# A small vision tower on one core: the state-space stage by quarters, tail values in one wide product, and idle products of TensorE

### Which function is being tuned?

```python
h = tok(x)                       # 2x2 conv, then single-head attention over 144 tokens
h = h + lru(layernorm(h))        # linear recurrence with complex decay, per channel
h = h + ffn(layernorm(h))
return h

def lru(x):                      # state-space stage
    b = x.astype(complex64) @ B_norm.T
    s = associative_scan(a_j * a_i, a_j * b_i + b_j)   # along the tokens
    return (s @ C.T).real

def ffn(x):
    h = rmsnorm(x, ln1_w)
    q, k, v = h @ wq.T, h @ wk.T, h @ wv.T             # 4 query heads, 2 key/value heads of 16
    q, k = rope(q), rope(k)
    x = x + attention(q, k, v, causal=True) @ wo.T     # the second attention
    flat = rmsnorm(x, ln2_w)
    ...                                                # top 2 of 8 experts, gated MLP
```

### Which lines change?

- State-space stage: the loops over quarters are broken into functions of one quarter (`scanned`, `turned_back`, `joined`, `centred`, `square`, `var`, `statistics`, `queries`, `keys`, `unrotated`, `rotated`), whose bodies are those of the loops of before, and each engine calls them in a written-out order. `states_out(h)` holds the two output products of quarter `h`.
- TensorE gets idle products, whose results nobody reads: 14 ahead of the first output product and three times 2 between the first quarters' products, with 288 columns each.
- Tail values: the third kind's values were 8 products into 32 partitions each, of 32 columns; they are now 2 into 128 partitions, of 128 columns, for all heads, and VectorE copies out the valid 32-partition blocks in four small copies beside one wide one. The values of the 16 last tokens lie in tiles `va` of their own, zero below row 16, so that a full 128-row product may be used; ScalarE copies the two transposes out at once.
- The tiles for the router's weights are 40 instead of 72 columns wide, and their transposes as well. GpSimd clears two more tiles at the start.

```diff
-        wtok = both("wtok", [TC, NT, 72])
+        wtok = both("wtok", [TC, NT, 40])
+        va = both("va", [128, PAIRS, 128])
...
-        on = [t[:, 2, 0:2 * S] for t in t4]
+        on = [t[:, 2, 0:2 * S].rearrange("q (r s) -> q r s", r=2) for t in t4]
...
+                def statistics(h):
+                    log(1, 2, h, rms, 2, 1 + EPS_RMS)
+                    log(1, 1, h, rstd, 0, 1.0)
+                    root(2, h, rms)
+                    root(1, h, rstd)
+
+                square(1, 0)
+                statistics(0)
+                square(1, 1)
+                statistics(1)
+                square(1, 2)
+                statistics(2)
+                square(1, 3)
+                statistics(3)
+
                 def values_out(st):
                     act.wait_ge(s_v2.sem, s_v2.at(r, 1, st))
                     A(vt[st][:, 0:PAIRS, :].rearrange("q i e -> q (i e)"), PS[:, 4 * st, :], ACT.Copy)
-                    A(vt[st][0:QB, PAIRS:, :].rearrange("q i e -> q (i e)"), PS[0:QB, 4 * st + 1, :],
-                      ACT.Copy).then_inc(s_v2e.sem, 1)
+                    A(va[st][0:QB, :, :].rearrange("q i e -> q (i e)"), PS[0:QB, 4 * st + 1, :], ACT.Copy).then_inc(s_v2e.sem, 1)
...
-                        A(pt[st][:, 0:QA], b[:, 0:QA], ACT.Copy)
-                        A(pt[st][0:QB, QA:2 * QA], b[0:QB, QA:2 * QA], ACT.Copy).then_inc(s_pt2.sem, 1)
+                        A(pt[st][:, 0:2 * QA], b[:, 0:2 * QA], ACT.Copy).then_inc(s_pt2.sem, 1)
...
+                unrotated(0)
+                unrotated(1)
+                unrotated(2)
+                unrotated(3)
+                rotated(0, 0)
+                rotated(1, 0)
+                rotated(0, 1)
+                rotated(1, 1)
+                rotated(0, 2)
+                rotated(1, 2)
+                rotated(0, 3)
+                rotated(1, 3)
...
+                scanned(0)
+                turned_back(0)
+                scanned(1)
+                turned_back(1)
+                joined(0)
+                scanned(2)
+                joined(1)
+                turned_back(2)
                 normed(0)
-                for n, h in TURNS:
-                    if n == 0 and h < 3:
-                        normed(h + 1)
-                    rotate(n, h)
+                scanned(3)
+                joined(2)
+                turned_back(3)
+                normed(1)
+                joined(3)
+                normed(2)
+                rotate(0, 0)
+                rotate(0, 1)
+                rotate(0, 2)
+                normed(3)
+                rotate(1, 0)
+                rotate(1, 1)
+                rotate(0, 3)
+                rotate(1, 2)
+                rotate(1, 3)
...
-                    V.tensor_copy(on[st], PS[:, 4 * st + 3, 0:2 * S]).then_inc(s_on.sem, 1)
+                    b = PS[:, 4 * st + 3]
+                    V.tensor_copy(on[st][:, :, 0:QA], b[:, 0:2 * QA].rearrange("q (r s) -> q r s", r=2))
+                    for j in range(2 * NKV):
+                        e, o = slice(HP * j, HP * j + HP), 2 * QA + 2 * QB * j
+                        last = V.tensor_copy(on[st][e, :, QA:S], b[e, o:o + 2 * QB].rearrange("q (r s) -> q r s", r=2))
...
+                def idle_products(h, n):
+                    pe.wait_ge(s_rm.sem, s_rm.half(r, 2, h))
+                    for _ in range(n):
+                        mm(bank(h, 1), avg, piece(xn, h), start=True, stop=True)
...
-                for n, h in TURNS:
-                    if n == 0:
-                        pe.wait_ge(norms[2]["nx"].sem, norms[2]["nx"].half(r, 1, h))
-                        pe.wait_ge(norms[1]["nx"].sem, norms[1]["nx"].half(r, 1, h))
-                        mm(bank(h, 0), wt[:, R_WQ2, :], piece(xr, h), start=True, stop=True)
-                        mm(bank(h, 1), q_rot[:, :], piece(xr, h), start=True, stop=True).then_inc(s_q2.sem, 1)
-                    else:
-                        pe.wait_ge(s_rp[0].sem, s_rp[0].half(r, 1, h))
-                        mm(bank(h, 0), wt[:, R_WK2, :], piece(xr, h), start=True, stop=True)
-                        mm(bank(h, 1), k_rot[:, :], piece(xr, h), start=True, stop=True).then_inc(s_k2.sem, 1)
-                    if (n, h) == (1, 2):
-                        values_in2(0)
+                idle_products(0, 14)
+                states_out(0)
+                idle_products(3, 2)
+                centred(1, h2, 0)
+                idle_products(3, 2)
+                states_out(1)
+                var(1, 0)
+                idle_products(3, 2)
+                centred(1, h2, 1)
+                queries(0)
+                states_out(2)
+                var(1, 1)
+                centred(1, h2, 2)
+                var(1, 2)
+                states_out(3)
+                queries(1)
+                centred(1, h2, 3)
+                queries(2)
+                var(1, 3)
+                keys(0)
+                keys(1)
+                queries(3)
+                keys(2)
+                keys(3)
+                values_in2(0)
                 values_in2(1)
...
-                    b = PS[:, 4 * st + 3, 0:2 * S].rearrange("q (r s) -> q r s", r=2)
+                    b = PS[:, 4 * st + 3]
                     pe.wait_ge(s_pt2.sem, s_pt2.at(r, w + 1))
                     if kind == 0 and i >= 1:
                         pe.wait_ge(s_h3.sem, s_h3.at(r, 2 * (i - 1) + st + 1))
-                    for p in range(2):
+                    if kind < 2:
                         for kv in range(NKV):
-                            e = slice(64 * p + HP * kv, 64 * p + HP * kv + HP)
-                            if kind == p:
-                                last = mm(b[e, :, 0:QA], vt[st][:, i, e], pt[st][:, 2 * QA * kv:2 * QA * (kv + 1)], start=True, stop=True)
-                            elif kind == 2:
-                                o = 2 * QB * (2 * p + kv)
-                                mm(b[e, :, QA:S], vt[st][:, i, e], pt[st][:, o:o + 2 * QB], start=True, stop=False)
-                                last = mm(b[e, :, QA:S], vt[st][0:QB, PAIRS + i, e], pt[st][0:QB, QA + o:QA + o + 2 * QB],
-                                          start=False, stop=True)
+                            e = slice(64 * kind + HP * kv, 64 * kind + HP * kv + HP)
+                            last = mm(b[e, 0:2 * QA], vt[st][:, i, e], pt[st][:, 2 * QA * kv:2 * QA * (kv + 1)], start=True, stop=True)
+                    else:
+                        o = b[:, 2 * QA:3 * QA]
+                        mm(o, vt[st][:, i, :], pt[st][:, 0:QA], start=True, stop=False)
+                        last = mm(o, va[st][:, i, :], pt[st][:, QA:2 * QA], start=False, stop=True)
                     last.then_inc(s_o2.sem, 1)
...
-                        last = mm(PS[:, 4 * st + 3, 2 * S:3 * S], wt[:, k, :], on[st][:, j * S:(j + 1) * S], start=(j == 0),
-                                  stop=(j == 1))
+                        last = mm(PS[:, 4 * st + 3, 0:S], wt[:, k, :], on[st][:, j, :], start=(j == 0), stop=(j == 1))
```

More of the change, by code:

```diff
@@ L258, in vit_tower @@
         s_rp, s_rq = ([Count(f"{n}_{i}", 2) for i in "qk"] for n in ("s_rp", "s_rq"))
-        TURNS = ((0, 0), (0, 1), (1, 0), (0, 2), (1, 1), (0, 3), (1, 2), (1, 3))
         s_kd = Count("s_kd", 6)
@@ L417, in _ @@
             for st in range(2):
+                nc.gpsimd.memset(va[st][:, :, :], 0.0).then_inc(s_pk, 1)
+            for st in range(2):
                 nc.gpsimd.memset(ot[st][:, :, :], 0.0).then_inc(s_out[st], 1)
@@ L461, in _, with unrotated @@
                         nc.gpsimd.tensor_tensor(part(zin[st][:, k], a), part(t[:, i], a), part(t[:, j], a), op).then_inc(s_ra.sem, 1)
-                for h in range(4):
+                def unrotated(h):
                     st, a = h // 2, h % 2
@@ L468, in _, with rotated @@
                         nc.gpsimd.tensor_tensor(part(ab[st][:, k], a), part(t[:, 2 * k], a), part(t[:, 2 * k + 1], a), op).then_inc(s_rc.sem, 1)
-                for n, h in TURNS:
+                def rotated(n, h):
                     st, a = h // 2, h % 2
@@ L530, in _ @@
             act.wait_ge(s_pset, 7)
+            act.wait_ge(s_pk, 4)
             nc.scalar.preload_act_table_set("natural_log_exp_and_others")
@@ L574, in _, with square, log @@
                 attn1_out(2 * U1 - 1)
+                def square(n, h):
+                    s = norms[n]
+                    if n == 3:
+                        act.wait_ge(s_h3.sem, pair_ready(r, h))
+                        A(piece(sq, h), piece(h3, h), ACT.Square).then_inc(s["sq"].sem, 1)
+                    else:
+                        act.wait_ge(s["cen"].sem, s["cen"].half(r, 1, h))
+                        A(piece(sq, h), bank(h, 0), ACT.Square).then_inc(s["sq"].sem, 1)
+                def log(n, m, h, dst, e, scale):
+                    act.wait_ge(norms[n]["var"].sem, norms[n]["var"].half(r, 1, h))
```

(78 more changed lines are left out.)

### Where does the old version spend its time?

The page is one execution under the profiler, slowest core; times in us unless marked ns, Lnnn a source line. Parts: engine busy times, 40 slices in busy tenths (PEclk is TensorE's granted clock), DMA queues, the critical chain, the costliest instruction groups (busy, mean ns, idle before and its releaser), DMA issues.

```text
span 1026.5 us, 16538 instructions
## 1 busy us (share of the span) xinstructions
PE 893.8 (87%) x5662; PEld 627.2 (61%) x5662; DVE 750.7 (73%) x1600; ACT 523.2 (51%) x1662; POOL 222.4 (22%) x255
## 2 busy tenths in 40 slices
PE   3958899899995899899989489989998758998998
PEld 2635357777753545677766254667876535556886
DVE  7776655999668565589965866569995677557987
ACT  4723664544371466554457058654445525665444
POOL 8044101122105400122200630012220233002222
PEclk9978998999896889889998699989998969998999
DMA  5000000000100000000010000000000000000000
GB/s 177 2 1 0 1 1 1 2 1 13 36 2 0 1 1 1 1 1 2 13 35 2 0 1 1 2 1 1 3 12 12 2 0 1 1 1 0 2 12 12
DMA packets 11603, 9.13 MB, mean 9 GB/s; under 512 B 9856, under 2 KB 10112, under 8 KB 11520
## 3 DMA queue, kind: packets, MB, share of 16 engines
q1 hardware_dynamic: 11520, 8.08, 2.8%
HBM read 5.72 MB, written 2.36 MB: 8 GB/s over the span
## 4 chain that ended last, share of the span: by engine, by line
PE 72%; DVE 19%; ACT 5%; issue 2%; POOL 1%; DMA 0%; DVEq 0%
PE PS L1375 9%; PE PS L1362 5%; PE PS L1366 5%; PE PS L1367 4%; PE PS L1363 4%; PE PS L1236 4%; DVE km L854 4%; PE PS L1269 3%; PE PS L1251 3%; DVE km L885 3%; PE PS L1173 3%; PE PS L1282 2%; PE PS L1098 2%; PE PS L1129 2%; PE PS L1272 2%; PE PS L1273 2%
## 5 line engine op out<-in xcount | busy, mean ns | idle before, releaser
L700 ACT ACTIVATE sg<-PS 128x384 f32<-128x384 f32 x264 | 129.3, 491 | 167.7 <-PE PS L1363 162.8
L1037 DVE TENSOR_TENSOR tg<-sg,PS 128x384 f32<-128x384 f32 x264 | 143.4, 548 | 15.7 <-ACT sg L700 11.6
L492 POOL TENSOR_TENSOR km<-tg,km 128x384 f32<-128x384 f32 x88 | 89.1, 1012 | 287.1 <-DVE tg L1037 234.1
L1046 DVE TENSOR_TENSOR km<-tg,km 128x384 f32<-128x384 f32 x176 | 124.4, 707 | 9.3 <-ACT km L694 3.4
L1375 PE MATMUL PS<-km,w2t 128*64 128x192 f32 x1056 | 106.1, 337 | 2.5 <-DVE km L1046 2.5
L641 ACT ACTIVATE t<-PS,ex 128x128 f32<-128x128 f32 x256 | 89.5, 362 | 23.4 <-DVE ex L896 23.4
L1362 PE MATMUL PS<-xs,w1h 128*128 128x384 f32 x264 | 101.4, 384 | 0.0
L1366 PE MATMUL PS<-xs,w3h 128*128 128x384 f32 x264 | 94.9, 359 | 2.5 <-DVE tg L1037 2.5
L1367 PE MATMUL PS<-xs,w3l 128*128 128x384 f32 x264 | 90.9, 344 | 0.0
L1363 PE MATMUL PS<-xs,w1l 128*128 128x384 f32 x264 | 90.7, 344 | 0.0
L1375 PEld LDWEIGHTS PS<-km,w2t 128*64 128x64 f32 x1056 | 68.4, 137 | 31.9 <-issue 21.2
(11 more groups left out here) (199 smaller groups left out, 1952.6 us busy)
## 6 DMA issues: line engine op xcount, KB each, us to landing
img<-in_x_dram SPq DMA_DIRECT2D x8, 288.0 KB, 3.9
out_dram<-ot SPq DMA_DIRECT2D x16, 144.0 KB, 2.3
km<-in_up_dram SPq DMA_DIRECT2D x2, 704.0 KB, 8.2
wt<-in_small_dram SPq DMA_DIRECT2D x1, 704.0 KB, 6.8
cst<-in_consts_dram SPq DMA_DIRECT2D x1, 544.0 KB, 5.5
w2t<-in_down_dram SPq DMA_DIRECT2D x1, 352.0 KB, 8.9
km<-in_small_dram SPq DMA_DIRECT2D x1, 192.0 KB, 5.5
km<-in_experts_dram SPq DMA_DIRECT2D x1, 64.0 KB, 6.5
```

The lines of the kernel that those rows point to most:

```text
L492: nc.gpsimd.tensor_tensor(hh[:, n % HH], tg[:, n % 3], wbs[:, c % 2], ALU.mult).then_inc(s_hp.sem, 1)
L700: A(sg[:, n % 2], PS[:, n % 2, 0:CW], ACT.Silu).then_inc(s_sg.sem, 1)
L1037: V.tensor_tensor(tg[:, n % 3], sg[:, n % 2], PS[:, 2 + n % 2, 0:CW], ALU.mult).then_inc(s_tg.sem, 1)
L1046: V.tensor_tensor(hh[:, n % HH], tg[:, n % 3], wbs[:, c % 2], ALU.mult).then_inc(s_hd.sem, 1)
```

### How long did it take before?

| | before |
|---|---|
| median time | 1025.38 us |
| the profiled execution | 1028.25 us, span 1026.5 us |
| TensorE products busy | 893.8 us (87%) |
| VectorE busy | 750.7 us (73%) |
| ScalarE busy | 523.2 us (51%) |
| GpSimd busy | 222.4 us (22%) |
| mean granted TensorE clock | 0.913 of full speed |
| the chain that ended last | PE 72%, DVE 19%, ACT 5%, issue 2%, POOL 1% |

### Faster or slower?

Run time went down by 4.2%.

The changed kernel takes 982.32 us (median of four runs, 978.01 to 984.26) against 1025.2 us beside it; the ratio is 0.9584, 95% interval 0.9521 to 0.9647: faster by about 4%. The profiled execution took 984.26 us. The ratios given with the experiments leave out every run that lies over 1.5% above the fastest of its kernel: of the seven runs of the kernel before beside them (median 1024.92 us), those at 1007.73, 1009.59 and 1021.19 us remain, so these ratios are closer to 1 than the medians suggest, and the profiled execution of the kernel before (1028.25 us) is by this measure a slow one too. Between the fastest runs of the two kernels, 1007.73 and 978.01 us, lie 29.7 us, not 43.

What follows compares the result with a forecast made beforehand. The prediction took TensorE to set the second attention's pace and VectorE's scans and rotations to fill the state-space stage's first part. Its terms summed as 1025.4 - 24 - 20 = 981 us, range 967 to 998.

Steps and rivals of the forecast that it cites:

- the tail values: Second attention: wide passes save TensorE 0.92 us a tail, 32 times, 29 us in all; 24 us counted.
- the state-space stage: First scan to last rotation: ordering by quarters brings back half of VectorE's 10.4 us idle, 5 us a round, 20 in all.
- the masks of the keys: Masks on VectorE after the state-space stage: they start that much earlier; no separate size given.
- delay little: State-space stage: idle products raise the clock before the first output product but delay little; no size given.
- the five copies on VectorE: Second attention: one 0.46 us copy becomes five, four small at about 0.15 us each; projection and next work's weights wait.
- the narrower transposes: Router weights: their narrower transposes weigh nothing in the time.
- The other side: Scans behind norms cost 4 us a round, copies shrink tail saving to 10: about 1031 us; chance of over 0.5% slower 0.02.

### Why was the prediction right in the time, and where two of its terms were not?

Forecast were 981 us, as 24 us less from the tail values and 20 us less from the state-space stage; measured were 982.32 us, at a ratio of 0.9584. That the total came out so close is luck. The second attention gave about 9 us by its length at full clock, instead of 24; the state-space stage gave 26.8 instead of 20, and the masks of the keys took back 3.0. That is 33 us, which would have made about 992; the fastest runs of the two kernels, 1007.73 and 978.01 us, are 29.7 us apart. The other 11 us between the two profiled spans go with a higher granted clock, in the second attention and in code that hardly changed, which no term forecast.

**The main cause: the state-space stage ordered by quarters.** The stretch from the first scan to the last rotation fell from a mean of 36.45 us to 29.76 us in each of four rounds, 26.8 us of the 44.0 us between the two profiled spans. The forecast had half of VectorE's 10.4 idle microseconds coming back, 5 us a round; the stretch became 6.7 shorter. Of idle time 5.5 us came back (10.4 to 4.9 us), as forecast. The other 1.2 us were in no term: VectorE is busy for 24.9 us instead of 26.1 with as many instructions, mostly because two of the eight scans of a round got shorter. The last one, beside which GpSimd now rests, took 0.73 us instead of 1.28, and the fifth 0.99 instead of 1.34. Four kernels separate order and clock in this stretch: 36.45 us with neither (clock 0.72), 34.33 with idle products alone in the old order (clock 1.00), 31.14 with the order alone (clock 0.79), 29.76 with both (clock 1.00). The order is worth 5.3 us a round without idle products and 4.6 with them; the idle products 2.1 us in the old order, where they were 29 a round, and 1.4 in the new one, where they are 20. That the idle products "delay little" held: the first output product waits 1.77 us more for GpSimd after the last of them. The mechanism was right: what went are above all VectorE's waits for the chain of the last quarters. The Trainium skill, "TensorE: Matmul & The Clock Gate", section "What's actually happening", says that an idle array falls to 1.2 GHz and that work brings 2.4 GHz back; the traces agree, with two passes of 288 columns at 1.33 us behind an idle wait of 8.55 us, and at 0.75 us with idle products ahead.

**Masks.** That the masks of the keys only start earlier missed a cost. They grew from 6.89 to 7.64 us a round, 3.0 us in all, since more of GpSimd's last sums now run beside them: it is busy for 4.58 us there instead of 3.35. In the changed kernel five of the twelve masks of a round run beside it and take 1.05 us on average, and the other seven take 0.48 each.

**The tail values: the step that failed.** The forecast took 29 us off TensorE's path and gave back only 5, for the five copies on VectorE and a ScalarE nearer to its limit. The products did their part: a tail value went from 1.41 to 0.45 us, and with the four small copies left out, so that the tail's outputs were not brought on, a period of the second attention (three kinds of work of both streams, two of them tails) took 11.85 us at full clock instead of 14.02, which over 16 periods is 35 us. ScalarE was busy for 9.47 of these 11.85 us and not the limit. But the copies lie in full between the tail value and what TensorE does next, the projection and the next work's transposes: with them the period is 13.45 us, 1.60 more, for two times 0.78 us of copies. Leaving them out brought the kernel to 957.21 us, 25.1 less. The size of one copy was not the fault (estimated at 0.15 us, measured at 0.19); the fault was the belief that TensorE would have other work while VectorE copied. In the kernel before it had: the narrow products themselves, as VectorE's idle time of 2.71 us ahead of its copy shows, hid VectorE's chain. Once they were short, VectorE's chain set the pace at that point, although VectorE is busy in only 9.8 of 13.45 us. At full clock the stage gave 9 us instead of 24, and 14.4 as the clock was granted; with the narrow tail put back alone the kernel took 998.11 us, 15.8 more.

**What was in no term.** 16 periods, each 0.57 us shorter (14.02 to 13.45), are 9 of the second attention's 14.4 us. The other 5, and the 5.8 us outside the changed stages, go with the granted clock: the one round of before with a clock of 0.99 in this stage took 58.03 us, 2.0 more than 56.00 at 0.98 after, where the others took 60.6 to 60.7 at 0.94. The stretch from the last residual to the next first scan is mostly the expert products; new in it are the narrower transposes and, at its end, the first of the idle products. It lasted 147.99 to 148.42 us at a clock of 0.93 to 0.94 before, and 146.53 to 147.16 at 0.94 after. The kernel before with idle products added took 148.40 us for this stretch at 0.93 and 143.48 at 0.98, in one execution; the changed kernel without idle products took 143.45 to 143.48 at 0.98. So at the same clock the wide and the narrow transposes take the same time, as forecast. The stretch ahead of the first scan took 65.72 us at 0.97 before and 63.89 at 1.00 after. Why the clock was granted differently there is open; it was not predicted, and it is not claimed for the change.

**The other side.** The forecast's way to a slower kernel had both parts: scans held up by norms that wait for TensorE, and copies holding the projection. The first was small (VectorE's waits between the first scan and the last rotation back are 0.71 and 0.46 us, where 4 us a round were feared). The second was real and had the right size: the saving was to shrink to 10 us, and at full clock 9 were left of 35.

### What carries over to other kernels?

When an engine that sets the pace is relieved of small instructions, look at what they hid: follow the results to the next instruction of that same engine, and put every added copy on that path at full price unless the timeline shows other work to fill the time. Whether another engine could take such copies at less cost was not tried here. A stage in which an engine idles at the end of each step can gain from ordering by pieces on all engines at once, here more than from a faster clock (5.3 against 2.1 us a round). When runs scatter by 2%, compare stages at the same granted clock before medians, and do not take a close hit of the total as proof of its terms.

### What did the runs show of the hardware?

- A copy out of PSUM of 32 partitions by 32 elements takes 0.19 us on VectorE, and 128 by 256 only 0.42 us: four small ones cost nearly twice the large one, with a thirty-second of its elements each.
- A mask of the keys (128x512, in and out of SBUF) takes 0.48 us when GpSimd rests: all 28 such masks of the changed kernel. All 20 that run beside a sum of GpSimd take 0.68 to 1.27 us (shortest, median and longest in nanoseconds in the line below). In the kernel before, 12 of 16 masks beside GpSimd took 1.01 to 1.28 us, the other four 0.48.

```profile
L933 DVE TENSOR_SCALAR km<-k,cst x48: 473/478/1274, 93.6 to 822.7; 128x512 f32<-128x512 f32 x48
```

  The Trainium skill, "SBUF — State Buffer", section "Who interferes with whom", says that VectorE and GpSimd share a pair of ports that one instruction holds exclusively, and that such a scaling can contend. The trace agrees in the time: in one round the five masks beside GpSimd took 1.05 us on average and the seven behind them 0.48; that it is the ports, no run here shows.
- A scan of 128x288 on VectorE takes 0.72 to 0.73 us when GpSimd rests. Beside GpSimd's sums 24 of 28 took 0.98 to 1.34 us; the other four, the first scan of each round, took 0.75 us.

```profile
L878 DVE TENSOR_TENSOR_SCAN km<-decay,km x32: 725/1277/1342, 63.9 to 800.4; 128x288 f32<-128x288 f32 x32
```

- Without idle products TensorE's granted clock was 0.50 over the first 13.1 us of the state-space stretch, with 6.87 us of products in them, and 1.00 from about 316 us on, with 14.85 of 18.01 us busy: the kernel's own products brought it back.
- The same stretch of code, mostly expert products, took 143.48 us at a mean granted clock of 0.98 and 148.40 us at 0.93, two rounds apart in one execution.
